# Copies and key pieces on POOL between its result transfers, with six result buffers, another order at the seam and another layout of the read-back

## The chip, the core and the metric

One core of a Trainium2 chip. TensorE (PE) multiplies and transposes, VectorE (DVE) and ScalarE (ACT) work element by element and can read PSUM, GpSimd (POOL) works element by element in SBUF and writes the descriptors of indirect transfers, SyncE (SP) issues the other transfers; sixteen DMA engines move the data. Each engine runs its own instructions in order; between engines there are semaphores. The metric is the device time of one execution in microseconds.

## What is computed

x has 4 batches of 1024 tokens with 128 features. The layer normalizes x and adds three things to it: causal attention (key size 64), a shared gated network of 256 hidden units, and for each token the one expert of 16 with the highest router logit.

```python
xn = _layernorm(x)
scores = einsum('bqk,bsk->bqs', xn @ w_q, xn @ w_k) * 64 ** -0.5      # causal
att = einsum('bqs,bse->bqe', softmax(scores), (xn @ w_v1) @ w_v2)
logits = xn @ w_router.T                                               # 16 experts, top 1
masked = (sigmoid(logits) * one_hot(top)).T[:, :, None] * xn
gate, up = split(einsum('eth,ehf->etf', masked, gate_up_proj))
experts = einsum('etf,efh->eth', up * silu(gate), down_proj).sum(0)
shared = silu(xn @ w_gate.T) * (xn @ w_up.T) @ w_down.T
out = x + att + shared + experts
```

## The kernel before

Tokens lie in 32 tiles of 128 (`NT`), eight groups of four tiles (`NG`, `GT`), two groups a batch. All of `res` (x, and what is added to it) stays in SBUF. Products that need precision are done in two parts, a rounded high part and the rest: `k_hi` and `k_lo` for keys, `xeh` and `xel` for rows, `weh` and `wel` for weights.

Stages, in order of time: the groups' normalization, projections and shared network (to about 66 us); attention of batches 0 to 2 (`phase_c`, to 122 us); the expert loop (`phase_d`, 123 to 198 us); attention of batch 3 (`phase_e`, to the end). During `phase_c` POOL scatters each token's row, with its number (`ID`) and its score (`SCORE`) behind it, into `scratch`, sorted by expert (L460); between these transfers it works on the low weight parts (`weights_lo`, L431).

The loop goes over `NP` = 24 pairs of slot tiles; each tile has one expert, and the last pair has one tile. For pair p: SP loads its rows into one of two buffers (`load_rows`, L339); PE transposes them two steps ahead (`transpose_rows`), ACT and DVE split them (`rows_hi`, `rows_lo`); in step p PE does `gate_up(p)`, then `down(p - 2)`, then `transpose_hidden(p - 1)`, then `transpose_rows(p + 2)`. ACT does the silu of the gate scaled by the score (`esg`, L1057), DVE the product with the other half (`eh`, L842) and the copy of the transposed hidden rows (`eht`, L836). ACT copies the result to `y` (L1050, `NY` = 3 buffers), and POOL sends each tile's rows to their tokens' places in `y_rows` in HBM by indirect transfer (L468). So that a row buffer can be loaded again, its numbers and scores have to be kept: ACT copies the scores (`slot_score`, L992), DVE the numbers (`ids`, L855); SP's next load into the buffer waits for both (`ids_kept`, `scores_kept`) and for PE's transposes.

DVE also splits the last batch's keys and queries inside the loop (`between`, L816: `split_k` in pairs 4 and 6). In the last steps (`drain`) PE does the first four score blocks of batch 3, DVE their row maxima, ACT two exponentials. Then `phase_e`: score block i has (i + 1) x 128 columns; its exponential `exp(b, i)` waits for its maximum; `transposes(b, n)` of the probabilities go through `mid`, ACT copies them (`keep_pt`), PE weighs the values with them (`weigh`). Score blocks share PSUM: block 4 needs exponentials 0 and 1, block 5 the first four, block 6 five and block 7 six.

When all results have landed in HBM, SP reads them back in eight groups (`expert_out`, L363), POOL adds the first `ON_POOL` = 4 groups to `res` (L476), DVE the others (L756) and the attention of batch 3 (L771), and SP stores each group as it is complete (L315, L375).

Of the kernel before, what the change touches and what calls it, by code (L numbers as in the profile page):

```python
# [37 lines left out]
def build(nc, x, w_small, w_gate_up, w_down, scratch, y_rows, out):  # L38
# [12 lines left out]
    EB = NE // B  # L51
    assert (NE - ON_DVE) * 2 * FE == NT * LOW_PIECE and NP % 6 == 0 and NE == 1 << CODE and EMB == P and BG == 2 and FC == 2 and w_gate_up.shape[2] == GC
# [11 lines left out]
    with ExitStack() as ctx:  # L64
# [139 lines left out]
        k_hi_ready, k_lo_ready = sem("k_hi_ready"), sem("k_lo_ready")  # L204
# [15 lines left out]
        y_tiles = y_rows.rearrange("(t p) e -> p t e", p=P)  # L220
# [64 lines left out]
        def _(sp):  # L285
# [94 lines left out]
        def _(pool):  # L380
# [47 lines left out]
            pool.iota(rows[:, :, ID].bitcast(I32), pattern=[[P, NT]], base=0, channel_multiplier=1  # L428
                      ).then_inc(const_made, 1)
# [33 lines left out]

            for p in range(NP):
# [15 lines left out]
        def _(dve):  # L480
# [347 lines left out]

            def step(p, q, sent=None, r=None):
                loop = r is not None  # L830
                m = (r + 2) % NY if loop else p % NY
                if live(p - 1, loop):
                    dve.wait_ge(eht_done, p)
                    dve.wait_ge(ey_done, max(p - 2, 0) if not loop else p - 2)
                    n = used(p - 1)
                    dve.tensor_copy(eht[1 - q][:, 0:n, :, :].rearrange("p v c t -> p (v c t)"),  # L836
                                    mid[1][:, 0:n * FC * P]).then_inc(eht_ready, 1)
                if live(p, loop):
                    dve.wait_ge(esg_ready, p + 1)
                    n = used(p)  # L840
                    for v in range(n):
                        last = dve.scalar_tensor_tensor(out=eh[q][:, v, :], in0=esg[q][:, v, :],  # L842
                                                        scalar=slot_score[:, m, v:v + 1],
                                                        in1=big[q][:, v * GC + FE:(v + 1) * GC], op0=ALU.mult,
                                                        op1=ALU.mult)
                    last.then_inc(eh_ready, 1)
                if live(p + 2, loop):
                    rows_lo(p + 2, q)

            def rows_lo(p, q):  # L850
                dve.wait_ge(xeh_ready, p + 1)
                n = used(p)
                dve.tensor_tensor(flat(xel[q][:, 0:n, :]), rows_at(p)[:, 0:n * P],
                                  flat(xeh[q][:, 0:n, :]).bitcast(F32), ALU.subtract).then_inc(xel_ready, 1)
                dve.tensor_copy(ids[:, bass.ds(2 * p, 2)], xe[q][:, :, ID].bitcast(U32)).then_inc(ids_kept, 1)  # L855

            def drain(p):
                if p == NP - 1:
                    row_max(B - 1, 0)
                    row_max(B - 1, 1)  # L860
                if p == NP:
                    row_max(B - 1, 2)
# [9 lines left out]
        def _(act):  # L872
# [113 lines left out]
            def rows_hi(p, q, m):  # L986
# [3 lines left out]
                if not isinstance(p, int) or p >= 3:  # L990
                    act.wait_ge(eh_ready, p - 2)
                act.copy(slot_score[:, m, :], xe[q][:, :, SCORE]).then_inc(scores_kept, 1)  # L992
# [7 lines left out]
            def first_half(b, first):  # L1000
                if first:
                    for i in range(0 if b == 0 else EARLY_EXP, GT + 1):
# [14 lines left out]
            def second_half(b, following):  # L1017
                if following is not None:
                    split_q_hi(following, 0)
                for n in range(GT + 1, STEPS):  # L1020
# [5 lines left out]
                    if b == B - 2 and n == STEPS - 2:  # L1026
                        rows_hi(0, 0, 0)
                if b == B - 2:
                    rows_hi(1, 1, 1)
# [10 lines left out]

            def step(p, q, sent, r=None):
                loop = r is not None
                m = (r + 2) % NY if loop else p % NY
                if live(p - 2, loop):
                    act.wait_ge(ey_done, p - 1)
                    r = r if loop else (p - 2) % NY
                    if loop or sent:
                        act.wait_ge(y_sent[r], 32 * sent)
                    n = used(p - 2)
                    act.copy(flat(y[r][:, 0:n, :]), acc[q][:, 0:n * P]).then_inc(y_ready, 1)  # L1050
                if live(p, loop):
                    n = used(p)
                    act.wait_ge(egu_done, 2 * p + n)
                    act.wait_ge(eh_ready, max(p - 1, 0) if not loop else p - 1)
                    act.wait_ge(scores_kept, p + 1)
                    for v in range(n):
                        last = act.activation(esg[q][:, v, :], big[q][:, v * GC:v * GC + FE], ACT.Silu,  # L1057
                                              scale=slot_score[:, m, v:v + 1])
                    last.then_inc(esg_ready, 1)
                if live(p + 2, loop):  # L1060
                    rows_hi(p + 2, q, (m + 2) % NY)

            def drain(p):
                if p == NP - 1:
                    load_table(ACT.Exp)
                if p == NP:
                    for i in range(EARLY_EXP):
                        exp(B - 1, i)
# [5 lines left out]
        def _(pe):  # L1074
# [187 lines left out]
            def first_half(b, first):  # L1262
# [6 lines left out]
                if first and b:  # L1269
                    scores(b, GT)  # L1270
                if first:
# [107 lines left out]
NY = 3  # L1379
RETURN_ORDER = (0, 1, 4, 2, 5, 3, 6, 7)  # L1380
ON_POOL = 4
EARLY_MAX, EARLY_EXP = 3, 2
# [38 lines left out]
```

## Time and profile before

| what | value |
|---|---|
| median of 3 runs | 221.17 us (220.54 to 222.39) |
| the profiled execution | 220.56 us, of which the span from first to last instruction 218.8 us |
| granted PE clock, mean over the span | 0.998 of full |
| busy: PE, weight loads of PE, DVE, ACT, POOL | 207.9, 181.7, 152.4, 130.3, 130.0 us |
| chain of work that ended last | PE 84%, DVE 7%, POOL 2%, the rest waits and transfers |
| result transfers L468 | 47, 979 ns each, 46.0 us |
| read-back, stores | 8 x 256 KB; 7 x 256 KB, 192 KB and 64 KB |

Times in rows are microseconds from the span's start. A busy PE is pipelined, so distances from start to start tell more than durations. "idle before" is followed by what ended the wait. A transfer on POOL is the time in which POOL writes its descriptors, not that in which the data moves.

### The profile page before, as it was taken

The numbers are of one execution on the slowest core, as the hardware profiler recorded it, in microseconds if no ns is written. First come the engines' busy times: TensorE is split into PE (matmuls) and PEld (weight loads), VectorE is DVE, ScalarE is ACT, GpSimd is POOL, SyncE is SP. The second block draws the span as 40 slices with busy tenths as digits, with TensorE's granted clock in tenths as the row PEclk, the third lists the DMA queues.
The fourth block names the chain that finished last, engine by engine and source line by source line (L and its number), as shares of the span: only waits on it lengthen the run. The fifth ranks groups of instructions, "written<-read, shape, count | busy, mean of one in ns | idle before, by whom it ended". The sixth has DMA issues, their size and how long they took to land.

```text
span 218.8 us, 4918 instructions
## 1 busy us (share of the span) xinstructions
PE 207.9 (95%) x1416; PEld 181.7 (83%) x1417; DVE 152.4 (70%) x382; ACT 130.3 (60%) x329; POOL 130.0 (59%) x170
## 2 busy tenths in 40 slices
PE   4999999999999999999999999999999999988994
PEld 4878898988888799879889679898999889966894
DVE  2989869879767569797860366997566666666373
ACT  2376977877566757755774645555444454467741
POOL 3476883940288888888860006666576566775440
PEclk9999999999999999999999999999999999999999
DMA  5999999991055115511911212333223232100897
GB/s 133 322 374 323 247 262 222 145 350 51 4 130 147 37 40 128 139 51 37 225 43 49 49 48 60 90 78 92 72 78 95 83 89 69 34 0 3 238 310 220
DMA packets 30020, 28.26 MB, mean 129 GB/s; under 512 B 2579, under 2 KB 27162, under 8 KB 29360
## 3 DMA queue, kind: packets, MB, share of 16 engines
q1 hardware_dynamic: 27472, 23.77, 42.4%
q0 software_dynamic: 2528, 4.24, 6.1%
q8 instruction: 11, 0.18, 0.4%
q14 instruction: 9, 0.07, 0.1%
HBM read 14.28 MB, written 10.50 MB: 113 GB/s over the span
## 4 chain that ended last, share of the span: by engine, by line
PE 84%; DVE 7%; issue 3%; POOL 2%; DMA 1%; ACT 1%; ACTq 0%; POOLq 0%; DVEq 0%
PE acc L1258 11%; PE acc L1336 10%; PE big L1078 9%; PE big L1080 8%; PE big L1079 8%; PE acc L1138 7%; PE mid L1239 6%; PE mid L1325 5%; PE big L1223 4%; PE big L1226 4%; PE mid L1205 2%; PE big L1258 2%; PE mid L1108 2%; POOL ln L396 2%; PE acc L1099 1%
## 5 line engine op out<-in xcount | busy, mean ns | idle before, releaser
L468 POOL DMA_INDIRECT y_rows<-y,ids x47 | 46.0, 979 | 41.7 <-ACT y L1050 24.3
L460 POOL DMA_INDIRECT scratch<-rows,slot x32 | 33.9, 1061 | 17.8 <-DVE slot L692 12.7
L1258 PE MATMUL acc<-vr_all,pt 128*128 128x128 f32 x246 | 35.5, 279 | 0.1
L1258 PEld LDWEIGHTS acc<-vr_all,pt 128*128 128x128 f32 x246 | 31.5, 191 | 1.5 <-issue 0.9
L998 ACT COPY pt<-mid 128x512 f32<-128x512 f32 (+3 forms) x48 | 22.8, 476 | 16.2 <-PE mid L1239 16.1
L836 DVE COPY eht<-mid 128x512 f32<-128x512 f32 (+1 forms) x24 | 16.3, 680 | 20.7 <-PE mid L1325 20.7
L742 DVE TENSOR_REDUCE negmax<-big 128x1 f32<-128x128 f32 (+7 forms) x32 | 23.9, 754 | 9.5 <-PE big L1226 9.2
L983 ACT ACTIVATE prob<-big,negmax 128x128 f32<-128x128 f32 (+7 forms) x32 | 23.7, 742 | 10.1 <-DVE negmax L742 9.8
L1050 ACT COPY y<-acc 128x256 f32<-128x256 f32 (+1 forms) x24 | 8.8, 368 | 34.7 <-PE acc L1336 34.7
L1336 PEld LDWEIGHTS acc<-wed,eht 128*128 128x128 f32 x188 | 24.5, 191 | 3.2 <-issue 1.4
L1336 PE MATMUL acc<-wed,eht 128*128 x188 | 25.1, 276 | 0.8 <-DVE eht L836 0.8
L1239 PE MATMUL mid<-identf,prob 128*128 128x128 f32 x144 | 24.5, 275 | 0.1
L842 DVE SCALAR_TENSOR_TENSOR eh<-esg,slot_score,big 128x256 f32<-128x256 f32 x47 | 20.5, 477 | 2.1 <-ACT esg L1057 1.6
L1078 PE MATMUL big<-weh,xeh 128*128 x47 | 20.7, 440 | 1.1 <-issue 0.6
L1223 PE MATMUL big<-k_hi,q_hl 128*128 128x512 f32 (+3 forms) x48 | 18.7, 390 | 2.3 <-ACT prob L983 1.6
L1057 ACT ACTIVATE esg<-big,slot_score 128x256 f32<-128x256 f32 x47 | 19.9, 478 | 1.5 <-PE big L1080 1.5
L1226 PE MATMUL big<-k_lo,q_hl 128*128 128x512 f32 (+3 forms) x48 | 18.6, 392 | 0.0
L1080 PE MATMUL big<-weh,xel 128*128 x47 | 18.5, 393 | 0.0
L444 POOL TENSOR_SCALAR rows<-res,ln,ln 128x128 f32<-128x128 f32 x20 | 18.1, 918 | 0.5
L1239 PEld LDWEIGHTS mid<-identf,prob 128*128 128x128 f32 x144 | 17.5, 142 | 1.2 <-ACT prob L983 1.0
L1079 PE MATMUL big<-wel,xeh 128*128 x47 | 18.4, 392 | 0.0
L396 POOL TENSOR_TENSOR ln<-ln,minus_half 128x4 f32<-128x4 f32 x8 | 8.9, 1113 | 10.1 <-DVE ln L520 10.1
(141 smaller groups left out, 454.9 us busy)
## 6 DMA issues: line engine op xcount, KB each, us to landing
we_raw<-w_gate_up SPq DMA_DIRECT2D x4, 1024.0 KB, 10.3
scratch<-blank SPq DMA_DIRECT2D x1, 3120.0 KB, 26.5
xe<-scratch SPq DMA_DIRECT2D x24, 130.0 KB
q_raw<-qk_all SPq DMA_DIRECT2D x8, 256.0 KB, 4.8
k_raw<-qk_all SPq DMA_DIRECT2D x8, 256.0 KB, 5.0
wed<-w_down SPq DMA_DIRECT2D x1, 2048.0 KB, 30.8
expert_out<-y_rows SPq DMA_DIRECT2D x8, 256.0 KB, 5.1
out<-res SPq DMA_DIRECT2D x7, 256.0 KB, 3.5
```

Of the source, the lines that this page charges most:

```text
L460: pool.indirect_dma_start(scratch, bass.IndirectOffsetOnAxis(ap=slot[:, t:t + 1], axis=0), rows[:, t, :], None).then_inc(row_sent[t % FLY] ...
L468: pool.indirect_dma_start(y_rows, bass.IndirectOffsetOnAxis(ap=ids[:, t:t + 1], axis=0), y[p % NY][:, t % 2, :], None, bounds_check=NT * P ...
L742: dve.tensor_reduce(negmax[:, i:i + 1], buf[:, at:at + (i + 1) * P], AX.X, ALU.max, negate=True).then_inc(max_ready, 1)
L983: act.activation(prob[i][:, 0:(i + 1) * P], buf[:, at:at + (i + 1) * P], ACT.Exp, bias=negmax[:, i:i + 1], accum_out=den[:, i:i + 1]).then ...
L1078: pe.matmul(dst, wh, mh, start=True, stop=False)
L1079: pe.matmul(dst, wh, ml, start=False, stop=False)
L1080: return pe.matmul(dst, wl, mh, start=False, stop=True)
L1223: pe.matmul(dst, q, k_hi[:, k0:k1], start=True, stop=False)
L1226: last = pe.matmul(dst, q, k_lo[:, k0:k1], start=False, stop=True)
L1239: last = pe.transpose(mid[n % 2][:, r * P:(r + 1) * P], prob[g * GT + r][:, kb * P:(kb + 1) * P], identf[:, :])
L1258: last = pe.matmul(weighed(b, g, r), pt[n % 2][:, cols], v, start=kb == 0 and (r == 0 or own_bank), stop=True, skip_group_check=True)
L1336: last = pe.matmul(acc[q][:, v * P:(v + 1) * P], eht[q][:, v, c, :], flat(wed[:, bass.ds(e[v], 1), c * P:(c + 1) * P]), start=c == 0, stop ...
```

## The change

The score and number copies go from ACT and DVE to POOL, which does them five pairs ahead, and the split of the last batch's keys goes from DVE to POOL: 304 columns ahead of the loop, the rest in pieces of 36, each as two copies of 18 columns and one subtraction. They stand between the two transfers of a pair (score copy, number copy, half a piece) and ahead of the first (the other half, and the subtraction of the piece before). Results and kept scores get six buffers. At the seam PE does score block 2 one step earlier and in `phase_e` interleaves score blocks with transposes and weighing in another order; ACT does the last pair's silu and the table load before the third last result copy, four exponentials in the drain instead of two, and in `phase_e` each exponential behind a probability copy; DVE does the last pair's product before the copy of hidden rows. The number written for a token is such that the four rows that a partition of a group reads back lie next to each other in HBM. POOL adds three groups instead of four, and the order of the read-back is another.

```diff
-        y_tiles = y_rows.rearrange("(t p) e -> p t e", p=P)
+        y_groups = y_rows.rearrange("(g p j) e -> g p j e", p=P, j=GT)
...
-                sp.dma_start(expert_out[:, t, :], y_tiles[:, t, :]).then_inc(y_back[g], 16)
+                sp.dma_start(expert_out[:, t, :], y_groups[g]).then_inc(y_back[g], 16)
...
-            pool.iota(rows[:, :, ID].bitcast(I32), pattern=[[P, NT]], base=0, channel_multiplier=1
-                      ).then_inc(const_made, 1)
+            pool.iota(rows[:, :, ID].bitcast(I32).rearrange("p (g j) -> p g j", j=GT),
+                      pattern=[[GC, NG], [1, GT]], base=0, channel_multiplier=GT).then_inc(const_made, 1)
...
+            def keep_ids(p):
+                q = p % 2
+                pool.wait_ge(xe_loaded[q], 8 * (p - q) + 16)
+                pool.tensor_copy(ids[:, 2 * p:2 * p + 2], xe[q][:, :, ID].bitcast(U32)).then_inc(ids_kept, 1)
+
+            def keep_scores(p):
+                q = p % 2
+                pool.wait_ge(xe_loaded[q], 8 * (p - q) + 16)
+                if p >= NY:
+                    pool.wait_ge(eh_ready, p - NY + 1)
+                pool.tensor_copy(slot_score[:, p % NY, :], xe[q][:, :, SCORE]).then_inc(scores_kept, 1)
+
+            def last_keys_hi(first, stop):
+                pool.tensor_copy(k_hi[:, first:stop], k_raw[:, first:stop]).then_inc(k_hi_pieces, 1)
+
+            def last_keys_lo(first, stop, n):
+                pool.wait_ge(k_hi_pieces, n)
+                last = pool.tensor_tensor(k_lo[:, first:stop], k_raw[:, first:stop],
+                                          k_hi[:, first:stop].bitcast(F32), ALU.subtract)
+                if first < S // 2 <= stop or stop == S:
+                    last.then_inc(k_lo_ready, 1)
...
+            last_keys_hi(0, K_FIRST)
+            last_keys_lo(0, K_FIRST, 1)
+            for p in range(AHEAD):
+                keep_ids(p)
+                keep_scores(p)
             for p in range(NP):
                 pool.wait_ge(ids_kept, p + 1)
                 pool.wait_ge(y_ready, p + 1)
                 for t in range(2 * p, 2 * p + used(p)):
+                    if t % 2:
+                        if p + AHEAD < NP:
+                            keep_scores(p + AHEAD)
+                            keep_ids(p + AHEAD)
+                        if k_column(p) < S:
+                            last_keys_hi(k_column(p), k_column(p) + K_PIECE // 2)
+                    elif p:
+                        if k_column(p - 1) < S:
+                            last_keys_hi(k_column(p - 1) + K_PIECE // 2, k_column(p))
+                        if 1 < p and k_column(p - 2) < S:
+                            last_keys_lo(k_column(p - 2), k_column(p - 1), 2 * p - 1)
                     pool.indirect_dma_start(y_rows, ...
...
             def between(p):
                 if p == 4:
-                    split_k(B - 1, 0)
-                if p == 5:
                     split_q_lo(B - 1, 0)
                 if p == 6:
-                    split_k(B - 1, 1)
-                if p == 7:
                     split_q_lo(B - 1, 1)
...
+                if not loop and p == NP - 1:
+                    expert_hidden(p, q, m)
+                    keep_hidden(p - 1, 1 - q, loop)
+                    return
...
-                dve.tensor_copy(ids[:, bass.ds(2 * p, 2)], xe[q][:, :, ID].bitcast(U32)).then_inc(ids_kept, 1)
...
-                act.copy(slot_score[:, m, :], xe[q][:, :, SCORE]).then_inc(scores_kept, 1)
...
                     for n in range(GT):
                         keep_pt(b, n)
-                        if n < GT - 1:
+                        if b == B - 1:
+                            exp(b, GT + n)
+                        elif n < GT - 1:
                             exp(b, GT + n + 1)
...
+                if not loop and p == NP - 1:
+                    expert_gate(p, q, m, loop)
+                    load_table(ACT.Exp)
+                    keep_rows(p - 2, q, sent)
+                    return
+                if not loop and p == NP:
+                    exp(B - 1, 0)
+                    exp(B - 1, 1)
...
                 if p == NP:
-                    for i in range(EARLY_EXP):
-                        exp(B - 1, i)
+                    exp(B - 1, 2)
+                if p == NP + 1:
+                    exp(B - 1, 3)
...
                 if first and b:
                     scores(b, GT)
+                    transposes(b, 0)
+                    scores(b, GT + 1)
+                    transposes(b, 1)
+                    weigh(b, 0)
+                    scores(b, GT + 2)
+                    scores(b, GT + 3)
+                    for n in range(1, GT):
+                        transposes(b, n + 1)
+                        weigh(b, n)
+                    return
...
                 if p == NP - 1:
                     scores(B - 1, 0)
                     scores(B - 1, 1)
+                    scores(B - 1, 2)
                 if p == NP:
-                    scores(B - 1, 2)
                     scores(B - 1, 3)
...
-NY = 3
-RETURN_ORDER = (0, 1, 4, 2, 5, 3, 6, 7)
-ON_POOL = 4
-EARLY_MAX, EARLY_EXP = 3, 2
+NY = 6
+AHEAD = 5
+K_FIRST, K_PIECE = 304, 36
+RETURN_ORDER = (0, 3, 1, 4, 2, 5, 6, 7)
+ON_POOL = 3
+EARLY_MAX = 4
```

## Rows read from the trace of the kernel before

**Rows 1.** Windows: us, then busy us (instructions) by engine, PE clock, transfer share, GB/s.

```profile
150.00:160.00 10.00, 9.98 (x68) 8.83 (x67) 6.71 (x18) 4.40 (x15) 6.37 (x8) 1.00 0.28 76
190.00:198.00 8.00, 7.24 (x55) 6.14 (x54) 4.94 (x12) 4.62 (x13) 5.50 (x6) 1.00 0.02 0
198.00:204.00 6.00, 4.76 (x29) 3.44 (x28) 3.00 (x5) 5.10 (x12) 2.27 (x3) 1.00 0.13 34
```

**Rows 2.** Chain of waits: start us, us, what; the loop's `down` products, first and last.

```profile
129.66 0.89 PE acc L1336 x8
...
189.91 0.89 PE acc L1336 x8
```

**Rows 3.** Timeline of POOL: start us, us, instruction [idle before it]; result transfers, first and late.

```profile
131.81 1.01 POOL L468 DMA_INDIRECT y_rows<-y,ids  x1 [18.60 <-ACT y L1050]
...
194.69 0.97 POOL L468 DMA_INDIRECT y_rows<-y,ids  x1 [0.41 <-issue]
195.97 0.97 POOL L468 DMA_INDIRECT y_rows<-y,ids  x1 [0.30 <-issue]
197.35 0.97 POOL L468 DMA_INDIRECT y_rows<-y,ids  x1 [0.41 <-issue]
...
199.91 0.97 POOL L468 DMA_INDIRECT y_rows<-y,ids  x1 [0.30 <-issue]
```

**Rows 4.** Waits of SyncE's queue: line waited for, us in total, times, longest.

```profile
SPq L359 <- DMA y_rows<-y,ids: 17.0, 1, 17.0
```

**Rows 5.** Timeline of SyncE: the read-back's issues.

```profile
202.19 5.72 SPq L363 DMA_DIRECT2D expert_out<-y_rows  x8
```

**Rows 6.** Windows, for the transfers: the last two numbers are share and GB/s.

```profile
202.19:203.40 1.21, 0.85 (x4) 0.48 (x3) 0.90 (x1) 1.04 (x4) 0.00 (x0) 1.00 0.07 20
212.00:216.00 4.00, 3.92 (x34) 3.62 (x32) 3.17 (x10) 1.70 (x4) 0.00 (x0) 1.00 1.02 298
218.00:218.80 0.80, 0.00 (x0) 0.00 (x0) 0.00 (x0) 0.00 (x0) 0.00 (x0) 0.60 0.00 0
11.00:16.00 5.00, 4.61 (x26) 3.57 (x24) 4.08 (x21) 4.23 (x10) 3.61 (x10) 1.00 1.07 375
```

**Rows 7.** Timeline of POOL while rows are scattered to their slots.

```profile
88.29 0.98 POOL L460 DMA_INDIRECT scratch<-rows,slot  x1 [0.17 <-issue]
89.30 0.40 POOL L435 TENSOR_TENSOR wel<-we_raw,weh 128x96 fp32r<-128x96 f32 x1
89.86 0.98 POOL L460 DMA_INDIRECT scratch<-rows,slot  x1 [0.17 <-issue]
```

**Rows 8.** Groups of POOL's instructions: count, busy us, mean ns, idle before.

```profile
L476 POOL TENSOR_TENSOR res<-res,expert_out 128x512 f32<-128x512 f32 x4 | 5.0, 1268 | 5.9 <-DMA expert_out<-y_rows 5.9
```

**Rows 9.** Timeline of POOL: short instructions at the start of the kernel.

```profile
0.31 0.10 POOL L1412 MEMSET const-float32-0.0<- 128x1 f32 x1 [0.31 <-issue]
0.34 0.10 POOL L1412 MEMSET const-float32-1.0<- 128x1 f32 x1
...
12.34 0.15 POOL L424 IOTA lastf<- 128x16 f32 x1
12.44 0.16 POOL L426 IOTA slot_first<- 1x48 f32 x1
```

**Rows 10.** Timeline at the seam: DVE, PE and ACT.

```profile
196.37 0.42 DVE L836 COPY eht<-mid 128x256 f32<-128x256 f32 x1 [0.83 <-PE mid L1325]
...
197.23 0.64 PE L1336 MATMUL acc<-wed,eht 128*128 x4
197.63 0.48 PE L1223 MATMUL big<-k_hi,q_hl 128*128 128x512 f32 x1
...
197.91 0.27 ACT L1050 COPY y<-acc 128x128 f32<-128x128 f32 x1 [0.57 <-PE acc L1336]
...
201.04 0.59 ACT L998 COPY pt<-mid 128x512 f32<-128x512 f32 x1 [0.67 <-PE mid L1239]
...
205.37 1.12 ACT L983 ACTIVATE prob<-big,negmax 128x1024 f32<-128x1024 f32 x1
```

More of the change, by code:

```diff
@@ L817, in between, with keep_hidden, expert_hidden @@
                 if p == 4:
-                    split_k(B - 1, 0)
-                if p == 5:
                     split_q_lo(B - 1, 0)
                 if p == 6:
-                    split_k(B - 1, 1)
-                if p == 7:
                     split_q_lo(B - 1, 1)
             phase_c(first_half, second_half)
+            def keep_hidden(p, q, loop):
+                dve.wait_ge(eht_done, p + 1)
+                dve.wait_ge(ey_done, p - 1 if loop else max(p - 1, 0))
+                n = used(p)
+                dve.tensor_copy(eht[q][:, 0:n, :, :].rearrange("p v c t -> p (v c t)"),
+                                mid[1][:, 0:n * FC * P]).then_inc(eht_ready, 1)
+            def expert_hidden(p, q, m):
+                dve.wait_ge(esg_ready, p + 1)
+                n = used(p)
+                for v in range(n):
+                    last = dve.scalar_tensor_tensor(out=eh[q][:, v, :], in0=esg[q][:, v, :],
+                                                    scalar=slot_score[:, m, v:v + 1],
+                                                    in1=big[q][:, v * GC + FE:(v + 1) * GC], op0=ALU.mult,
+                                                    op1=ALU.mult)
+                last.then_inc(eh_ready, 1)
             def step(p, q, sent=None, r=None):
@@ L831, in step @@
                 m = (r + 2) % NY if loop else p % NY
+                if not loop and p == NP - 1:
+                    expert_hidden(p, q, m)
+                    keep_hidden(p - 1, 1 - q, loop)
+                    return
                 if live(p - 1, loop):
[L833 to L837, printed above, removed]
-                if live(p, loop):
[L839 to L846, printed above, removed]
+                    keep_hidden(p - 1, 1 - q, loop)
+                if live(p, loop):
+                    expert_hidden(p, q, m)
                 if live(p + 2, loop):
@@ L860, in drain @@
                     row_max(B - 1, 1)
+                    row_max(B - 1, 2)
                 if p == NP:
-                    row_max(B - 1, 2)
+                    row_max(B - 1, 3)
             rows_lo(0, 0)
@@ L1001, in first_half @@
                 if first:
-                    for i in range(0 if b == 0 else EARLY_EXP, GT + 1):
+                    for i in range(GT + 1 if b == 0 else 0):
                         exp(b, i)
@@ L1038, in _, with expert_gate, keep_rows @@
             load_table(ACT.Silu)
+            def expert_gate(p, q, m, loop):
+                n = used(p)
+                act.wait_ge(egu_done, 2 * p + n)
+                act.wait_ge(eh_ready, max(p - 1, 0) if not loop else p - 1)
+                act.wait_ge(scores_kept, p + 1)
+                for v in range(n):
+                    last = act.activation(esg[q][:, v, :], big[q][:, v * GC:v * GC + FE], ACT.Silu,
+                                          scale=slot_score[:, m, v:v + 1])
+                last.then_inc(esg_ready, 1)
+            def keep_rows(p, q, sent, r=None):
+                loop = r is not None
+                act.wait_ge(ey_done, p + 1)
+                r = r if loop else p % NY
+                if loop or sent:
+                    act.wait_ge(y_sent[r], 32 * sent)
+                n = used(p)
+                act.copy(flat(y[r][:, 0:n, :]), acc[q][:, 0:n * P]).then_inc(y_ready, 1)
             def step(p, q, sent, r=None):
@@ L1043, in step @@
                 m = (r + 2) % NY if loop else p % NY
-                if live(p - 2, loop):
[L1045 to L1050, printed above, removed]
-                if live(p, loop):
[L1052 to L1059, printed above, removed]
+                if not loop and p == NP - 1:
[6 more added lines that the diff above has]
+                    exp(B - 1, 1)
+                if live(p - 2, loop):
+                    keep_rows(p - 2, q, sent, r)
+                if live(p, loop):
+                    expert_gate(p, q, m, loop)
                 if live(p + 2, loop):
-                    rows_hi(p + 2, q, (m + 2) % NY)
+                    rows_hi(p + 2, q)
             def drain(p):
-                if p == NP - 1:
-                    load_table(ACT.Exp)
                 if p == NP:
-                    for i in range(EARLY_EXP):
-                        exp(B - 1, i)
+                    exp(B - 1, 2)
+                if p == NP + 1:
+                    exp(B - 1, 3)
             phase_d(act, step, drain, between)
```

15 lines of the change are left out of this document (9 added, 6 removed).

## The prediction

> **What bounds the kernel now.** I read the windows first: in the expert loop PE (TensorE) is busy 9.98 of 10 us at full granted clock; only around the seam to the last batch's attention does it stand idle, 0.76 us in 190 to 198 and 1.24 us in 198 to 204 [rows 1]. The chain of waits says the same: it runs through PE's own lines, and twenty pairs of experts take 189.91 - 129.66 = 60.25 us, 3.01 each [rows 2]. So nothing that takes work off ACT or DVE can shorten the loop. What a change can win is the 2.0 us of seam; what it can lose is anything that makes PE, or the end, wait.
>
> POOL is the engine that the change loads. In the loop it only sends results, 47 transfers, two a pair. Late, where the results to be sent already lie there, the transfers follow each other at 1.28 us inside a pair (194.69 to 195.97) and 1.38 across pairs (195.97 to 197.35): 2.66 us is the least that a pair costs POOL, and 3.01 is what PE gives it. The spare is 0.35 us a pair. The last transfer ends at 199.91 + 0.97 = 200.88 [rows 3]. SyncE waits 17.0 us for these transfers before it asks for the read-back [rows 4], at 202.19 [rows 5]. From then on the transfer engines are the second limit: 4.2 MB (2.1 read back, 2.1 stored) with a share of 1.02 and 298 GB/s in 212 to 216 [rows 6].
>
> **The change, part by part.** *ACT and DVE lose work.* ACT loses 24 score copies, DVE 24 id copies and the key split. In the loop neither is what PE waits for [rows 1], so this is worth nothing there and costs nothing.
>
> *POOL's start.* The first 304 key columns and five pairs of copies stand ahead of the loop, where POOL is idle until 131.81 [rows 3]. Free.
>
> *POOL in the loop.* Between the transfers of a pair now stand a score copy, an id copy (2 columns each) and half a key piece (18 columns); ahead of the pair's first transfer the other half and a subtraction of 36 columns. What does one more instruction cost? While the rows were scattered to their slots, a subtraction of 96 columns stood between each two transfers: 88.29 to 89.86 is 1.57 us instead of 1.28, so an instruction of 0.40 us added 0.29; 0.11 is hidden [rows 7]. A subtraction of 512 columns takes 1.27 [rows 8], hence 2.09 ns a column and 0.20 fixed: 36 columns cost 0.275. No copy on POOL is in the trace. Low bound: a fill of one column, 0.03 us from start to start. High bound: the fixed part of the subtraction, 0.20 (0.155 from start to start). Nearest is the iota of 16 columns, nearly all fixed cost as a short copy is: 12.34 to 12.44, 0.10 from start to start, 0.15 long [rows 9]. I take that for all three. Waits: the gap across pairs carries two and is 0.10 longer than the one inside [rows 3], 0.05 each; the score copy has one more than the subtraction had.
> Inside the pair: 0.10 + 0.10 + 0.15 + 0.05 - 0.11 = 0.29. Ahead of it: 0.10 + 0.275 - 0.11 = 0.27. Together 0.56 a pair against 0.35 spare: POOL becomes slower than PE by 0.2 a pair.
> Low: 0.03 + 0.03 + 0.08 + 0.05 - 0.11 = 0.08 and 0.03 + 0.275 - 0.11 = 0.20, together 0.28, inside the spare. High: 0.155 + 0.155 + 0.24 + 0.05 - 0.11 = 0.49 and 0.195 + 0.275 - 0.11 = 0.36, together 0.85.
>
> The Trainium skill, "Perfetto Trace Analysis", GPSIMD Engine Instruction, calls the spans of POOL instructions unreliable and wants them timed from start to start. This trace agrees: 0.15 long, 0.10 apart [rows 9]. By the spans a pair would cost 0.71 instead of 0.56, and the sum below would come out nearly 3 us later.
>
> *When POOL is done.* Without the additions, from 131.81: 23 pairs at 2.66 and one single transfer, 131.81 + 61.2 + 0.97 = 193.96. The additions: pair 0 has only the inner ones (0.29), pair 1 these and hardly more (0.33), pairs 2 to 18 all (17 x 0.56 = 9.5), pairs 19, 20 and 21 the remaining key pieces (0.30, 0.27, 0.165): 10.9. So 204.85, 4.0 us later than before. Behind POOL's copies SyncE's loads of rows now queue. The copy for pair p stands in POOL's pair p - 5 and lets the load of pair p + 2 go about two PE steps (6 us) ahead of its transposes; less some 2 us for the load itself (an estimate, no row gives its landing) there is room for a lag of 4, and at pair 16, the last that matters, it is 2.7. Six result buffers are 18 us of reach, so ACT isn't held up. The loop hides the lag; the first to feel it is the read-back.
>
> *Keys at the seam.* The second half of the keys is complete with pair 21's subtraction. Its first transfer starts 0.97 + 2 x 2.66 before POOL's end, at 198.55, so the keys are there at 198.4. PE's fifth score block started at 197.63 [rows 10]: 0.8 late. The block takes about 0.9, and what follows waits for the fourth exponential (about 199.0, below) anyway: 0.3 on PE.
>
> *The joint.* PE's last expert work hangs on DVE's copy of the hidden rows (196.37 + 0.42, then 197.23) in either order, so moving score block 2 ahead only fills a hole. ACT's last result copy (197.91 + 0.27) still stands before the fourth exponential, which would be ready at 198.18 + 0.9 = 199.1, slightly earlier than now. But the eighth now stands behind four probability copies instead of three, and the third of them behind transposes that PE does only after the last score block. From a copy of 0.59 for 512 columns and an exponential of 1.12 for 1024 [rows 10], and less for fewer columns (estimates): 199.5 + 0.6 + 0.8 + 0.5 + 0.9 = 202.3 until that block may start, 1.2 on PE, then 0.4 + 1.0 + 0.3 + 1.1 = 206.3. Before, the eighth ended at 205.37 + 1.12 = 206.5. Worth nothing, 0.4 either way.
>
> *Read-back.* Each partition now reads four neighbouring rows, 2 KB in one piece, instead of four pieces of 512 B. Nearest for large pieces is 11 to 16, where weights come in, 375 GB/s; for 512 B it is the 298 [rows 6]. 2.1 MB takes 5.6 us instead of 7.0, the two bounds. POOL adds three groups instead of four, DVE one more; both wait for transfers there, so it is hidden.
> The Trainium skill, "DMA: Bandwidth & Descriptors", Why small descriptors are slow (HBM only), gives a fixed cost of about three cycles a packet with beats of 32 bytes. By that, as an estimate, 19 cycles for 16 beats become 67 for 64: 13% better instead of 26%, 6.2 us, and a sum 0.6 longer. No row here holds 2 KB pieces alone.
>
> **The sum.** Read-back asked for at 202.19 + 4.0 = 206.2; 1.2 us in which hardly anything moves (share 0.07); 5.6 us read-back; 7.0 us stores, 2.1 MB at 298; 0.8 us at the end in which nothing moves [rows 6]. Span 220.8. Of before the same sum gives 202.2 + 1.2 + 14.1 + 0.8 = 218.3 against 218.8. PE's path, 0.3 late, gives 219.1 and is covered. So +2.0 us of span. The profiled execution took 220.56, 1.76 beyond its span: 222.6 for the new one. The median of the runs is 0.6 above the profiled one: **223.2 us**, 0.9% more. About 1% is what a measurement of this kernel can tell from no change.
>
> **Rivals.**
> *POOL keeps pace* (0.28 a pair): the transfers end within 1 us of before, the read-back wins its 1.4, but the end is PE's chain, unchanged: 220.5 to 221.7. For it: a fill costs 0.03. Against: a copy also reads, and all that reads on POOL costs more. It decides below 0.35 a pair; spacing transfers that nobody waits for then changes nothing.
> *The price is near the high bound*: additions of 16.6, transfers end at 210.5, read-back at 211.9, span 226.5, time 228.9; PE then waits for rows and keys too. For it: the subtraction's 0.20. Against: that has two inputs.
> *The seam closes* (the other side): all 2.0 us of PE's idle time [rows 1] go and POOL keeps pace: 221.2 - 2.0 = 219.2. For it: more exponentials come before the last results. Against: the sum of the joint, and keys that now come from POOL. It decides if the eighth exponential ends before 205.
>
> **How the numbers follow.** POOL falls behind, by 0.36 to 0.75 a pair: 0.58, its own range 221.3 to 226.5; of that 0.38 is above 223.4 (1%) and 0.20 below. Pace kept: 0.27, no change. High price: 0.07, slower. Seam closes: 0.08, faster. So faster 0.08, same 0.47, slower 0.45. The range 220.2 to 227.0 leaves out the last two cases and little of the others.
>
> **What would show it.** POOL's distance from pair to pair in the loop: 3.2 if I am right, 3.0 if it keeps pace. The read-back asked for at 206 or at 203. PE's pairs unchanged at 3.01. The read-back at more than 330 GB/s. The eighth exponential's end near 206.5. I am wrong if a short copy on POOL costs much less or more than 0.10, or if PE waits for something in the loop that I take for its own work.

## The result: 1.8% slower, and the profile after

The changed kernel takes 225.59 us (median of ten runs, 224.25 to 225.95), the kernel before 221.17 (ten runs on the same chip, 220.54 to 222.68); the ratio, formed from the runs of both (the quotient of the two medians is 1.020), is 1.0177, 95% interval 1.0148 to 1.0206. It is slower by more than the 1% that a measurement can tell; 223.2 was forecast, with a range that reaches to 227.0. The profiled execution took 223.47 us, less than any of the ten; its span is 221.4 us, theirs 222.2 to 224.1. Two more executions on record, of 226.39 and 226.97 us, are not among the ten.

The head of the page of the changed kernel:

```profile
span 221.4 us, 4981 instructions
## 1 busy us (share of the span) xinstructions
PE 207.1 (94%) x1416; PEld 181.5 (82%) x1417; DVE 149.1 (67%) x355; ACT 128.3 (58%) x305; POOL 150.3 (68%) x279
```

POOL is busy 20 us longer, ACT and DVE 2 and 3 us less, PE the same. The timeline of POOL in the changed kernel: the first transfer, one pair in the middle of the loop, and the end (start us, us, instruction, [idle before it]):

```profile
131.86 1.01 POOL L513 DMA_INDIRECT y_rows<-y,ids  x1 [3.60 <-ACT y L1108]
...
144.79 1.00 POOL L513 DMA_INDIRECT y_rows<-y,ids  x1 [0.17 <-issue]
145.80 0.20 POOL L476 COPY slot_score<-xe 128x2 f32<-128x2 f32 x1
145.92 0.19 POOL L469 COPY ids<-xe 128x2 uint32<-128x2 uint32 x1
146.04 0.20 POOL L479 CAST k_hi<-k_raw 128x18 fp32r<-128x18 f32 x1
146.41 0.98 POOL L513 DMA_INDIRECT y_rows<-y,ids  x1 [0.16 <-issue]
147.39 0.21 POOL L479 CAST k_hi<-k_raw 128x18 fp32r<-128x18 f32 x1
147.56 0.26 POOL L483 TENSOR_TENSOR k_lo<-k_raw,k_hi 128x36 fp32r<-128x36 f32 x1
147.98 1.00 POOL L513 DMA_INDIRECT y_rows<-y,ids  x1 [0.17 <-issue]
...
197.94 0.29 POOL L483 TENSOR_TENSOR k_lo<-k_raw,k_hi 128x36 fp32r<-128x36 f32 x1
...
203.56 0.98 POOL L513 DMA_INDIRECT y_rows<-y,ids  x1 [0.31 <-issue]
```

A pair takes 147.98 - 144.79 = 3.19 us on POOL, with no wait for a result in it (every gap is "issue"); before, the least was 2.66 [rows 3]. Both kernels send the first transfer at the same time, 131.8 to 131.9; the last one ends at 204.54 instead of 200.88. SyncE waits longer for the transfers and asks for the read-back 3.61 us later than before [rows 4, 5]. SyncE's queue in the changed kernel, its wait and its request for the read-back:

```profile
SPq L360 <- DMA y_rows<-y,ids: 20.4, 2, 19.2
...
205.80 3.67 SPq L364 DMA_DIRECT2D expert_out<-y_rows  x8
```

Windows of the changed kernel (columns as in [rows 1]; the last two numbers are transfer share and GB/s):

```profile
150.00:160.00 10.00, 9.99 (x70) 8.94 (x69) 6.22 (x14) 4.12 (x12) 8.98 (x22) 1.00 0.27 76
190.00:198.00 8.00, 6.89 (x49) 5.44 (x47) 4.76 (x10) 5.70 (x16) 7.01 (x15) 1.00 0.05 15
198.00:204.00 6.00, 5.67 (x37) 4.55 (x38) 2.88 (x4) 3.17 (x8) 4.61 (x6) 1.00 0.02 0
207.00:210.00 3.00, 2.89 (x25) 2.69 (x26) 0.65 (x1) 1.57 (x3) 1.27 (x1) 1.00 0.83 281
210.00:214.00 4.00, 4.00 (x39) 4.00 (x38) 2.52 (x3) 1.83 (x4) 2.85 (x2) 1.00 1.00 331
214.00:218.00 4.00, 2.18 (x19) 1.89 (x17) 3.62 (x12) 0.64 (x2) 0.00 (x0) 1.00 1.14 342
218.00:220.00 2.00, 0.00 (x0) 0.00 (x0) 0.00 (x0) 0.00 (x0) 0.00 (x0) 0.54 1.07 309
220.00:221.40 1.40, 0.00 (x0) 0.00 (x0) 0.00 (x0) 0.00 (x0) 0.00 (x0) 0.50 0.06 15
```

PE's loop is unchanged (9.99 of 10 us; twenty pairs take 59.78 us, from 129.54 to 189.32, where the chain before took 60.25). PE is through at 215.17 + 1.01 = 216.18, 0.3 us later than before (215.92), but the transfers now run on to 220.0 without a break: the end has gone from PE's chain to them. At the seam PE and ACT show (timelines of the changed kernel; the third line is PE's last product):

```profile
198.33 0.47 PE L1287 MATMUL big<-k_hi,q_hl 128*128 128x512 f32 x1 [0.88 <-issue]
...
206.90 0.33 PE L1303 MATMUL mid<-identf,prob 128*128 128x128 f32 x1 [0.94 <-ACT prob L1034]
...
215.17 1.01 PE L1322 MATMUL big<-vr_all,pt 128*128 128x128 f32 x6
...
198.23 0.20 ACT L1034 ACTIVATION_READ_ACCUMULATOR prob<-big,negmax 128x1 f32 x1
...
205.62 1.14 ACT L1034 ACTIVATE prob<-big,negmax 128x1024 f32<-128x1024 f32 x1
```

The first wait of PE, 0.88 us, is for the keys, which POOL completes at 197.94 + 0.29 = 198.23 (the profile names no releaser; with the keys split ahead of the loop, below, the wait is gone); the second is for the eighth exponential, which ends at 206.76. The fourth exponential is complete at 198.23 + 0.20 = 198.43.

### The profile page after: what moved, and what is told of

It is laid out like the page before. It is cut to its first block and busy times, and to the rows that moved or that the text cites. A ratio compares the mean times of both kernels' runs of the same rounds, so it can differ in the third digit from the quotient of the medians.

```text
span 221.4 us, 4981 instructions
## 1 busy us (share of the span) xinstructions
PE 207.1 (94%) x1416; PEld 181.5 (82%) x1417; DVE 149.1 (67%) x355; ACT 128.3 (58%) x305; POOL 150.3 (68%) x279
## 5 line engine op out<-in xcount | busy, mean ns | idle before, releaser
L513 POOL DMA_INDIRECT y_rows<-y,ids x47 | 46.6, 992 | 11.9 <-issue 8.0
L461 POOL DMA_INDIRECT scratch<-rows,slot x32 | 35.1, 1096 | 17.8 <-DVE slot L737 12.7
```

Source lines behind the costliest of these rows:

```text
L461: pool.indirect_dma_start(scratch, bass.IndirectOffsetOnAxis(ap=slot[:, t:t + 1], axis=0), rows[:, t, :], None).then_inc(row_sent[t % FLY] ...
```

## The experiments

Three theories: (1) POOL's additions exceed its spare, it falls behind, and the read-back comes late; (2) the new seam or the new form of the read-back loses; (3) PE waits for keys that POOL delivers late. Each kernel was timed against the kernel before on its own chip. The loop starts up to 1.4 us earlier or later from one profile to another, so the last column counts from each profile's own first transfer to the request for the read-back. Where PE paces POOL, the distance from pair to pair is a mean over the first 19 pairs and says what PE gives; the least is what a pair costs POOL itself.

| kernel | median us | ratio to before [95%] | POOL us a pair | first transfer | read-back asked | between |
|---|---|---|---|---|---|---|
| before | 221.17 | 1 | 3.01, paced by PE (least 2.66) | 131.81 | 202.19 | 70.38 |
| changed | 225.59 | 1.0177 [1.0148, 1.0206] | 3.19 | 131.86 | 205.80 | 73.94 |
| keys_ahead | 221.88 | 0.9997 [0.9974, 1.0020] | 3.00, paced by PE (least 2.83) | 132.75 | 203.26 | 70.51 |
| spare_pieces | 225.48 | 1.0170 [1.0127, 1.0213] | 3.19 | 132.24 | 206.33 | 74.09 |
| keys_ahead_old_read | 222.12 | 1.0003 [0.9976, 1.0029] | as keys_ahead | 132.85 | 203.33 | 70.48 |
| keys_ahead_old_seam | 222.08 | 1.0017 [0.9985, 1.0049] | as keys_ahead | 133.19 | 203.54 | 70.35 |
| pieces_only | 222.00 | 1.0028 [1.0003, 1.0054] | 2.96 | 132.34 | 202.43 | 70.09 |
| ids_twice | 227.16 | 1.0257 [1.0231, 1.0282] | 3.31 | 133.21 | 209.53 | 76.32 |
| changed_less_stored | 223.56 | 1.0112 [1.0095, 1.0128] | 3.19 | 132.12 | 206.57 | 74.45 |
| keys_ahead_less_stored | 221.31 | 0.9993 [0.9973, 1.0014] | as keys_ahead | 132.42 | 202.94 | 70.52 |
| nothing_on_pool | 222.00 | 1.0010 [0.9989, 1.0030] | 3.00, paced by PE | 132.20 | 202.73 | 70.53 |
| exp_seven_first | 221.99 | 1.0013 [0.9994, 1.0033] | paced by PE | 132.92 | 203.42 | 70.50 |
| exp_both_copies_back | 221.93 | 1.0000 [0.9975, 1.0026] | paced by PE | 132.80 | 203.32 | 70.52 |
| changed_old_read | 225.73 | 1.0166 [1.0120, 1.0212] | as changed | 132.30 | 206.37 | 74.07 |

### All keys ahead of the loop, and pieces that nobody reads

keys_ahead splits all keys before the first pair, so no piece is left in the loop:

```diff
-            last_keys_hi(0, K_FIRST)
-            last_keys_lo(0, K_FIRST, 1)
+            last_keys_hi(0, S)
+            last_keys_lo(0, S // 2, 1)
+            last_keys_lo(S // 2, S, 1)
...
-K_FIRST, K_PIECE = 304, 36
+K_FIRST, K_PIECE = 1024, 36
```

> The changed kernel with all 1024 key columns split on POOL ahead of the loop (one copy, two subtractions of 512), none in the loop; the score and number copies stay between the transfers. Theory 1, POOL's lag: in the changed kernel a pair costs POOL 3.18 us against PE's 3.01. Without the pieces it should cost 1.38 + 1.51 = 2.89, less than 3.01, so POOL waits for PE again, the last transfer ends at 201 to 202 instead of 204.5, the read-back is asked for at 202.5 to 203.5 instead of 205.8, and the time falls by some 4 us, to 220 to 222. Theory 2, the other parts: if the order at the seam or the layout of the read-back is what costs, the time stays at 224 or above although POOL keeps pace.

spare_pieces is the same, with pieces of the same sizes in their old places that write to spare tiles:

```diff
-                            last_keys_hi(k_column(p), k_column(p) + K_PIECE // 2)
+                            spare_hi(k_column(p), k_column(p) + K_PIECE // 2)
...
-                            last_keys_lo(k_column(p - 2), k_column(p - 1), 2 * p - 1)
+                            spare_lo(k_column(p - 2), k_column(p - 1), 2 * p - 1)
```

> As keys_ahead, but the loop has pieces of the same sizes at the same places again, which go into spare columns that nobody reads. So POOL lags as in the changed kernel (3.18 a pair), but PE never waits for keys. Theory 1, the lag costs through the read-back: 224.5 to 225.6, as the changed kernel, with the read-back at about 205.8. Theory 3, the changed kernel loses because PE waits at 198.3 for the last keys (1.0 us there): then this one is like keys_ahead, 222 or less.

POOL's timeline, first of keys_ahead, then of spare_pieces:

```profile
147.60 0.97 POOL L514 DMA_INDIRECT y_rows<-y,ids  x1 [0.30 <-issue]
...
149.05 0.98 POOL L514 DMA_INDIRECT y_rows<-y,ids  x1 [0.16 <-issue]
150.43 0.97 POOL L514 DMA_INDIRECT y_rows<-y,ids  x1 [0.40 <-issue]
151.39 0.21 POOL L476 COPY slot_score<-xe 128x2 f32<-128x2 f32 x1
151.51 0.20 POOL L469 COPY ids<-xe 128x2 uint32<-128x2 uint32 x1
151.88 0.98 POOL L514 DMA_INDIRECT y_rows<-y,ids  x1 [0.16 <-issue]
153.37 0.97 POOL L514 DMA_INDIRECT y_rows<-y,ids  x1 [0.52 <-issue]
```

```profile
151.61 1.00 POOL L527 DMA_INDIRECT y_rows<-y,ids  x1 [0.17 <-issue]
...
154.80 1.01 POOL L527 DMA_INDIRECT y_rows<-y,ids  x1 [0.17 <-issue]
```

Without the pieces a pair costs POOL 1.45 + 1.38 = 2.83 (147.60 to 149.05 to 150.43), less than PE's 3.01; its pairs come at PE's pace with idle time left (0.52 in the last line), and the whole loss is gone. With pieces that no engine waits for it is back, to the tenth of a per cent, though PE has its keys long before and is through at 215.78, no later than in the kernel before (215.92). So POOL's time is the cause, and theory 3 falls: PE's 0.88 us for the keys cost nothing at the end.

### The old read-back and the old seam, with all keys ahead

keys_ahead_old_read puts back layout, order and `ON_POOL`; keys_ahead_old_seam puts back the order of score blocks, exponentials and maxima on PE, ACT and DVE.

```diff
-                sp.dma_start(expert_out[:, t, :], y_groups[g]).then_inc(y_back[g], 16)
+                sp.dma_start(expert_out[:, t, :], y_tiles[:, t, :]).then_inc(y_back[g], 16)
...
-RETURN_ORDER = (0, 3, 1, 4, 2, 5, 6, 7)
-ON_POOL = 3
+RETURN_ORDER = (0, 1, 4, 2, 5, 3, 6, 7)
+ON_POOL = 4
```

> keys_ahead with the read-back of the kernel before: four pieces of 512 B for each partition, its order of groups, four groups added by POOL. Theory 1: with POOL in pace the read-back is little more than hidden; by the prediction it is up to 1.4 us longer in transfers, of which PE's end covers most: 0 to 1 us above keys_ahead. Theory 2: if the new layout or order is a loss, this is 1 us or more below keys_ahead.

```diff
-                    transposes(b, 0)
-                    scores(b, GT + 1)
...
-                    scores(B - 1, 2)
                 if p == NP:
+                    scores(B - 1, 2)
                     scores(B - 1, 3)
...
-EARLY_MAX = 4
+EARLY_MAX, EARLY_EXP = 3, 2
```

> keys_ahead with the order of PE, ACT and DVE at the seam as in the kernel before. My sum gave the new order nothing, 0.4 either way: within 0.5 us of keys_ahead, with the eighth exponential's end within 0.4 in both. Theory 2, the seam costs: 1 us or more below keys_ahead. If the seam closes the holes as the last rival said: 1 to 2 us above.

Neither differs from keys_ahead within the intervals: theory 2 falls. Where POOL keeps pace, neither part wins or loses more than the 0.3% that these intervals leave open.

### Less on POOL, more on POOL

pieces_only takes the other half away: the pieces stay in the loop, the copies go back to ACT and DVE.

```diff
-                        if p + AHEAD < NP:
-                            keep_scores(p + AHEAD)
-                            keep_ids(p + AHEAD)
...
+                dve.tensor_copy(ids[:, bass.ds(2 * p, 2)], xe[q][:, :, ID].bitcast(U32)).then_inc(ids_kept, 1)
...
+                act.copy(slot_score[:, m, :], xe[q][:, :, SCORE]).then_inc(scores_kept, 1)
```

> Score and number copies go back to ACT and DVE; the key pieces stay on POOL between the transfers. Theory 1 (what matters is whether POOL's additions to a pair exceed the spare of 0.35 us): pieces alone are a cast inside the pair, a cast and a subtraction ahead, by the changed kernel's rows 1.28 + 0.12 inside and 1.57 across, 2.97 us a pair against PE's 3.01; POOL keeps pace, the last transfer ends within 1 us of before (200.9 to 201.9), and the time is 221.0 to 222.7. The rival, that any instruction between two transfers delays the end by its own length (cost adds up without a threshold): the pieces are 0.31 us of the 0.55 added to a pair, so a bit over half of the loss stays, and the time is about 224.

ids_twice adds one copy of two columns to a pair:

```diff
                             keep_scores(p + AHEAD)
+                            pool.tensor_copy(spare_ids[:, 2 * p:2 * p + 2], ids[:, 2 * p:2 * p + 2])
                             keep_ids(p + AHEAD)
```

> The changed kernel, with one more copy of 2 columns on POOL in each of the 19 pairs that keep scores and numbers ahead, into spare columns that nobody reads. Theory 1: 0.12 us a pair more, all of it lag, 19 x 0.12 = 2.3 us; the read-back is asked for at about 208.1 and the time rises by 2.0 to 2.5 us over the changed kernel, to some 227.8. The rival, that the loss comes from the seam or the read-back's form and not from the lag: no change, 225.6. If the lag, now above 5 us in the last pairs, also delays the loads of rows, PE waits in the loop and the rise is more than 3 us.

POOL's timeline and SyncE's issue, first of pieces_only, then of ids_twice (there with PE's last product):

```profile
150.74 1.00 POOL L507 DMA_INDIRECT y_rows<-y,ids  x1 [0.16 <-issue]
151.75 0.21 POOL L479 CAST k_hi<-k_raw 128x18 fp32r<-128x18 f32 x1
152.12 0.99 POOL L507 DMA_INDIRECT y_rows<-y,ids  x1 [0.16 <-ACT y L1106]
...
153.70 1.01 POOL L507 DMA_INDIRECT y_rows<-y,ids  x1 [0.17 <-issue]
...
202.43 3.68 SPq L364 DMA_DIRECT2D expert_out<-y_rows  x8
```

```profile
149.98 1.01 POOL L515 DMA_INDIRECT y_rows<-y,ids  x1 [0.17 <-issue]
...
151.11 0.19 POOL L506 COPY spare_ids<-ids 128x2 uint32<-128x2 uint32 x1
...
153.29 1.00 POOL L515 DMA_INDIRECT y_rows<-y,ids  x1 [0.16 <-issue]
...
209.53 3.67 SPq L365 DMA_DIRECT2D expert_out<-y_rows  x8
...
218.91 1.01 PE L1324 MATMUL big<-vr_all,pt 128*128 128x128 f32 x6
```

The pieces alone make a pair of 2.96: POOL keeps pace, by 0.05, and the read-back is not late. The ratio of 1.0028 leaves at most 0.5% of loss. The rival, by which more than half of the loss would stay (224), falls: the cost has a threshold, PE's 3.01. Above it every 0.12 us counts: 3.31 instead of 3.19 a pair puts the read-back 76.32 - 73.94 = 2.38 us later, for 19 x 0.12 = 2.3 expected. The time rises by 0.8%, 1.8 us, a little under the 2.0 to 2.5 expected; the two intervals leave room for that. With this lag PE, too, loses time in the loop, which it didn't in the changed kernel: its twenty pairs take 61.93 us (130.90 to 192.83) instead of 59.78, and it is through at 219.92 instead of 216.18. The expectation gave late loads of rows as the reason for such a loss; the trace doesn't name its cause. The rise of more than 3 us that was expected with it didn't come: the transfers still end last, at about 224.8.

### Fewer bytes to store

In both kernels of this section the first seven stores write half of their tiles, so half of these tokens are not stored.

```diff
-                sp.dma_start(out_tiles[:, bass.ds(t, GT), :], res[:, bass.ds(t, GT), :]).then_inc(out_written, 16)
+                sp.dma_start(out_tiles[:, bass.ds(t, GT // 2), :], res[:, bass.ds(t, GT // 2), :]).then_inc(out_written, 16)
```

> The changed kernel with half of each of the first seven stores left out (two tiles of four; 0.92 MB less; these tokens of the output are not written). If the end is set by the transfers, which run without a break from the read-back to the end, it falls: DVE's last addition ended at 217.7 and needs only a last store of some 2.4 us behind it, so by 1.3 to 2.5 us, to 223.1 to 224.3. If PE's chain or the additions set the end, it stays within 0.5 us of 225.6.

> The kernel with all keys ahead of the loop, with the same half of seven stores left out (these tokens of the output are not written). There PE's attention ends last, and the stores of the first seven groups are done by then: 0 to 0.7 us less than with all stores, 221.2 to 221.9. If the transfers set the end here too, it falls by 1.3 us or more, as in the changed kernel.

The changed kernel falls from 1.0177 to 1.0112, 1.4 us; keys_ahead from 0.9997 to 0.9993, 0.1 us. So bytes set the end in the changed kernel and not where POOL keeps pace, where PE's chain does: the end changes its owner, which is why theory 1 costs time although PE's loop is as fast as before. The other 2.5 us of the loss stay without these bytes. DVE's timeline, first of the kernel before, then of changed_less_stored:

```profile
215.56 0.75 DVE L771 SCALAR_TENSOR_TENSOR res<-big,rden,res 128x128 f32<-128x128 f32 x2 [0.20 <-PE big L1258]
```

```profile
213.97 1.23 DVE L801 TENSOR_TENSOR res<-res,expert_out 128x512 f32<-128x512 f32 x1 [0.45 <-DMA expert_out<-y_rows]
...
217.93 0.86 DVE L816 SCALAR_TENSOR_TENSOR res<-big,rden,res 128x128 f32<-128x128 f32 x3
```

Before, DVE's last additions wait for PE and end at 216.31. Here DVE waits for a late read-back until 213.97, then adds without a pause to 218.79, and the last store follows. So the late read-back reaches the end twice: through DVE's additions, and through the bytes that are stored behind them.

### Nothing on POOL, and two attempts at the seam

nothing_on_pool is keys_ahead with the copies back on ACT and DVE, as in pieces_only; exp_seven_first is that with the seventh exponential ahead of the third probability copy (first cut); exp_both_copies_back moves the fourth exponential ahead of the last result copy too (second cut).

```diff
+                        if b == B - 1 and n == GT // 2:
+                            exp(b, GT + n)
                         keep_pt(b, n)
                         if b == B - 1:
-                            exp(b, GT + n)
+                            if n != GT // 2:
+                                exp(b, GT + n)
```

> Of the change all that isn't POOL's loop work: keys split by POOL ahead of the loop, copies back on ACT and DVE, and the new seam, the new read-back and six buffers kept. Theory 1 (POOL's additions are the whole loss, the rest of the change is worth nothing): within 0.5% of before, 220.8 to 222.3, POOL's transfers with 2.9 to 3.0 us a pair as PE gives them results. The rival, that the seam or the buffers lose something that POOL's lag hid: above 223. The rival that they win something: below 220.3.

> As the kernel with nothing on POOL, but in the last attention ACT does the seventh exponential before the third probability copy instead of behind it. With all keys ahead of the loop the seventh exponential stood 0.4 to 0.5 us behind its maximum, waiting for that copy, and PE stood still 0.94 us for the eighth. If PE's chain sets the end there, as the halved stores said: 0.2 to 0.6 us below the kernel without it. If the third copy, now 0.9 us later, makes PE wait as long for its weighing: no difference within 0.2 us.

```diff
                     exp(B - 1, 2)
-                if p == NP + 1:
                     exp(B - 1, 3)
```

> As the one before, and the fourth exponential moves ahead of the last result copy (0.27 us): PE's next block waits for the fourth exponential. If PE's chain sets the end: 0.2 us less again, some 0.4 to 0.8 below the kernel with nothing on POOL. If the read-back, now 0.7 us later because the last result is copied later, sets the end: 0.3 to 0.8 us more than the one before.

PE's timeline in exp_seven_first:

```profile
205.80 0.71 PE L1324 MATMUL acc<-vr_all,pt 128*128 128x128 f32 x4 [0.34 <-ACT pt L1045]
...
207.15 0.33 PE L1305 MATMUL mid<-identf,prob 128*128 128x128 f32 x1 [0.31 <-ACT prob L1030]
```

The wait of 0.94 for the eighth exponential, the same in nothing_on_pool, becomes 0.31, but the copy that is now late makes PE wait 0.34 elsewhere; the 0.29 us left is below what these runs tell, and none of the three differs from before. No version faster than the kernel before was found.

### The old read-back where transfers end last

```diff
-                sp.dma_start(expert_out[:, t, :], y_groups[g]).then_inc(y_back[g], 16)
+                sp.dma_start(expert_out[:, t, :], y_tiles[:, t, :]).then_inc(y_back[g], 16)
```

> The changed kernel with the read-back as before: four pieces of 512 B a partition, the old order, four groups added by POOL. With all keys ahead, where PE's chain ends last, the old read-back cost nothing; here the transfers end last, so its price must show if it has one. If pieces of 2 KB save what the prediction said, 1.4 us: ratio 1.024 against before, 1.4 us above the changed kernel's 1.0177. By the rates of the kernels with all keys ahead (334 against 300 GB/s in the same two microseconds, 298 against 278 over three): 0.5 to 0.8 us, ratio 1.020 to 1.0215. If the form is worth nothing: 1.0177.

The read-back alone on the transfer engines, from 1.1 to 4.1 us after the request, first of the changed kernel, then of changed_old_read:

```profile
206.90:209.90 3.00, 2.89 (x24) 2.69 (x25) 0.55 (x1) 1.47 (x3) 1.27 (x1) 1.00 0.82 273
```

```profile
207.47:210.47 3.00, 2.88 (x24) 2.68 (x25) 0.00 (x0) 1.46 (x3) 1.19 (x1) 1.00 0.92 260
```

The ratio is 1.0166, that of the changed kernel within both intervals: pieces of 2 KB are worth nothing measurable in the kernel's time even where the transfers end last. Of the expectations 1.4 us is excluded; the interval is 2 us wide, so the 0.5 to 0.8 us by the rates is not.

## Why the prediction was right, and where it was off

**POOL's additions: right.** 0.56 a pair was forecast, 3.19 - 2.66 = 0.53 came. Inside the pair 0.34 (forecast 0.29), across 0.19 (0.27). A copy of 2 columns takes 0.12 from start to start (145.80, 145.92, 146.04) where 0.10 was taken from the iota [rows 9]; across pairs, more of the additions is hidden than the 0.11 of [rows 7]: the gap before the transfer falls from 0.41 to 0.17. The spans say 0.19 to 0.20 for a copy: the Trainium skill ("Perfetto Trace Analysis", GPSIMD Engine Instruction) wants POOL timed from start to start, and these rows agree.

**POOL's end and the read-back: right.** Last transfer's end 204.54 (forecast 204.85), read-back asked at 205.80 (206.2). PE's loop did not feel the lag, as forecast.

**The seam: right in its effect.** Keys there at 198.23 (forecast 198.4), PE 0.88 late (0.8), the eighth exponential's end at 206.76 (206.3 to 206.5). Worth 0, within the 0.3% of the old seam's interval. The fourth exponential was ready earlier than forecast, at 198.43 instead of 199.1.

**The stretch from the read-back to the end: mis-sized.** 14.6 us was forecast, 15.6 came in the profile. The latency was right. The transfers took from 206.9 to 220.0, 13.1 us, not 12.6: the read-back ran at 281 GB/s, not at the 375 of the weights [rows 6] and not at the more than 330 that the prediction named as its sign; from 210 on 309 to 342 GB/s instead of 298 made up for most of it. And 1.4 us, not 0.8, passed at the end with almost nothing moving. The sum for the profiled execution, 222.6, becomes 222.6 - 0.4 + 1.0 + 0.3 (time outside the span, 2.07 instead of 1.76) = 223.5: its 223.47. And this profile is the kindest. In the three others in which POOL lags and everything is stored, 16.4 to 16.7 us pass from the request to the end (spare_pieces 223.0 - 206.33, changed_old_read 222.8 - 206.37, ids_twice 226.0 - 209.53), with transfers of 13.7 to 14.3 us; before it was 218.8 - 202.19 = 16.6. So the term that failed is the 5.6 us for the read-back; with 7.0, the other bound, the transfers would have been put at 14.0. The stretch did not get shorter, and nearly all of the lag comes through to the end. A lag of 3.56 to 3.71 us (column "between", less 70.38) costs 1.66 to 1.77%, 3.7 to 3.9 us; 5.94 us in ids_twice cost 2.57%, 5.7 us. The prediction let 2.0 of 4.0 come through.

**From the profile to the median: mis-sized.** 0.6 us was added, 2.1 came. The profiled execution was the shortest of the changed kernel. One cause can be seen in spare_pieces, whose POOL does the same in the loop: in its 16.7 us from read-back to end the last transfers run at 258 and 290 GB/s, where the changed kernel's profile has 309 to 342:

```profile
214.00:218.00 4.00, 1.77 (x15) 1.48 (x13) 3.63 (x9) 0.64 (x2) 0.95 (x1) 1.00 0.88 258
...
220.00:221.00 1.00, 0.00 (x0) 0.00 (x0) 0.00 (x0) 0.00 (x0) 0.00 (x0) 0.50 1.00 290
```

Once transfers end last, their rate in the single execution counts; the loop's start, 131.8 to 133.2 in these profiles, counts in any kernel. What makes the rate differ from one execution to the next no run here shows; this stays open. The two errors, 0.9 us in the profiled execution and 1.5 from it to the median, fell on the same side: 223.2 became 225.6, within the range that had been given to POOL's lag alone (221.3 to 226.5). The whole range, 220.2 to 227.0, holds an unchanged time too, and "same" had 0.47 against 0.45 for "slower"; that the time lies in it is weak evidence. What the runs bear out is the chain of steps: POOL's price, its lag, the late request.

**The rivals.** "POOL keeps pace" fails: 3.19 us a pair, above the 3.01 from which it decides; the mechanism itself is right, as pieces_only and keys_ahead show below that point. "High price" fails at 0.53. "The seam closes" fails: PE still stands 1.11 us in 190 to 198 and 0.33 in 198 to 204, and 0.94 more at 206.

## What to carry to other kernels

An engine that runs a periodic chain in order has a spare per period, and small additions are free up to its end and cost every tenth beyond it, times the number of periods: the pieces alone (2.96) and the copies alone (2.83) stay under 3.01 and cost at most 0.5% and 0.2% of the time, both (3.19) cost 3.6 us of lag. Add up all that a change gives such an engine before believing that each part is hidden, and look past the loop for the first that waits for it, here the read-back. Work that can be done where the engine stands idle, as the keys ahead of the loop, shouldn't be spread between the links of a chain.

## What the runs showed of the hardware

Neither form of the read-back came near the 375 GB/s of the weights. From 1.1 to 4.1 us after the request, before a store has moved, the eleven kernels with pieces of 2 KB read 253 to 313 GB/s, 290 in the mean, the three with pieces of 512 B 260 to 277, 269 in the mean. The windows of keys_ahead and of keys_ahead_old_read:

```profile
204.36:207.36 3.00, 2.04 (x17) 1.62 (x16) 1.69 (x2) 2.64 (x6) 1.26 (x1) 1.00 1.03 298
```

```profile
204.43:207.43 3.00, 2.04 (x17) 1.62 (x16) 1.22 (x1) 2.63 (x6) 1.19 (x1) 1.00 0.95 277
```

So the larger pieces read some 8% faster in the mean, with a spread among the kernels that is larger than this. The 13% that the prediction worked out from the Trainium skill ("DMA: Bandwidth & Descriptors", Why small descriptors are slow (HBM only)) is neither shown nor refuted by these windows; what limits both forms no run tells. SyncE issued the eight read-backs in 3.67 us with pieces of 2 KB and in 5.22 to 5.98 with pieces of 512 B.

In the rows shown, a transfer that follows a short instruction on POOL starts 0.16 to 0.17 us after it, one that follows another transfer 0.30 (0.40 to 0.41 across pairs, with two waits): part of the first small instruction between two transfers is free, and each further copy of 2 columns costs its full 0.12. In pieces_only one cast stands between the two transfers of a pair: 150.74 to 152.12 is 1.38, 0.10 more than the 1.28 with nothing between.
